# Expert weights in two large transfers, a four-deep ring for gathered rows, and 39 tiles instead of 40

**Profiler page.** How to read it: one execution, slowest core, us unless ns; L and a number is a source line. 1 busy time by engine, 2 the same in 40 slices (tenths; PEclk the granted TensorE clock), 3 DMA queues, 4 the chain that set the end, 5 groups by cost and what they waited for, 6 DMA issues and landing times.

```text
span 1062.0 us, 21712 instructions
## 1 busy us (share of the span) xinstructions
PE 933.2 (88%) x6240; PEld 770.7 (73%) x6241; DVE 577.1 (54%) x1258; ACT 412.2 (39%) x1026; POOL 469.1 (44%) x487
## 2 busy tenths in 40 slices
PE   2899989999899899998998617998998999999994
PEld 2677767667677677776777415887887888888883
DVE  5676775766757757667558732432333333343341
ACT  3555555564645545555543102221221222222220
POOL 4475665766756758667554850111111111111111
PEclk9999999999999999999988757998998999999998
DMA  6535555554656456455554587364754856461113
GB/s 197 170 117 162 172 203 185 173 178 142 214 178 216 151 172 218 165 170 199 182 174 159 190 290 237 79 206 128 220 160 116 246 141 166 106 190 30 26 19 94
DMA packets 82627, 173.67 MB, mean 164 GB/s; under 512 B 6984, under 2 KB 52104, under 8 KB 82568
## 3 DMA queue, kind: packets, MB, share of 16 engines
q1 hardware_dynamic: 68152, 157.51, 45.5%
q0 software_dynamic: 7296, 9.47, 5.1%
q10 hardware_dynamic: 7152, 6.35, 2.2%
HBM read 92.26 MB, written 83.15 MB: 165 GB/s over the span
## 4 chain that ended last, share of the span: by engine, by line
PE 64%; DMA 11%; DVE 10%; ACT 7%; issue 6%; SPq 0%; POOLq 0%; DVEq 0%; POOL 0%; ACTq 0%
PE psum L199 44%; DMA W<-split_weights 10%; ACT probs L688 6%; PE psum L1259 6%; PE psum L1247 5%; PE psum L1274 5%; DVE negmax L969 3%; PE psum L1369 3%; DVE oT L990 2%; DVE xin L869 1%; PE psum L1203 1%; DVE probsT L982 1%; DVE rinv L976 1%; DMA stage<-in_L_xattn_Wkv 1%; PE psum L1347 1%
## 5 line engine op out<-in xcount | busy, mean ns | idle before, releaser
L199 PE MATMUL psum<-W,xgT 128*128 x960 | 244.6, 412 | 12.6 <-issue 11.6
L199 PEld LDWEIGHTS psum<-W,xgT 128*128 128x128 f32 x960 | 185.4, 196 | 56.7 <-issue 14.1
L623 POOL DMA_INDIRECT x_scratch<-y_sb,y_row x40 | 62.4, 1561 | 357.5 <-DVE y_sb L1148 357.5
L568 POOL TENSOR_TENSOR probs<-probs,rinv 128x752 f32<-128x752 f32 x128 | 181.7, 1441 | 60.1 <-DVE rinv L976 59.7
L688 ACT ACTIVATE probs<-psum,negmax 128x376 f32<-128x376 f32 x256 | 145.0, 577 | 74.8 <-DVE negmax L969 74.8
L472 POOL TENSOR_TENSOR stage<-stage 128x1024 fp32r<-128x1024 f32 x46 | 109.4, 2378 | 105.3 <-ACT stage L674 105.3
L982 DVE COPY probsT<-psum 128x768 f32<-128x768 f32 x128 | 121.8, 951 | 48.0 <-PE psum L1259 47.6
L969 DVE TENSOR_REDUCE negmax<-psum 128x2 f32<-128x752 f32 x128 | 114.4, 935 | 46.5 <-PE psum L1247 45.5
L199 PEld LDWEIGHTS psum<-W,gT 128*128 128x128 f32 x960 | 115.2, 188 | 5.4 <-issue 1.9
L199 PE MATMUL psum<-W,gT 128*128 x960 | 116.1, 277 | 1.7 <-DVE gT L1135 1.7
L1142 DVE TENSOR_TENSOR g_sb<-psum,act_h 128x512 f32<-128x512 f32 x80 | 55.0, 687 | 105.7 <-PE psum L199 105.7
(11 more groups left out here) (147 smaller groups left out, 1133.5 us busy)
## 6 DMA issues: line engine op xcount, KB each, us to landing
split_weights<-stage SPq DMA_DIRECT2D x48, 1024.0 KB, 4.9
W<-split_weights SPq DMA_DIRECT2D x96, 512.0 KB, 4.7
stage<-in_L_ffn_w SPq DMA_DIRECT2D x48, 512.0 KB, 5.9
slot_rows<-filler SPq DMA_DIRECT2D x8, 2193.0 KB, 9.9
xg<-slot_rows ACTq DMA_DIRECT2D x40, 129.0 KB, 3.3
xin<-in_x SPq DMA_DIRECT2D x8, 256.0 KB, 3.5
stage<-in_L_xattn_Wkv SPq DMA_DIRECT2D x2, 1024.0 KB, 9.1
x<-in_x SPq DMA_DIRECT2D x8, 256.0 KB, 2.7
```

The lines of the kernel that those rows point to most:

```text
L199: ins = nc.tensor.matmul(outp, stationary(a), moving(b), start=first and n == 0, stop=last and n == 2, **kw)
L568: nc.gpsimd.tensor_tensor(both_heads, both_heads, rinv[:, q % 2, 2 * c:2 * c + 2].unsqueeze(2).broadcast_to([P, 2, NKV]), ALU.mult).then_i ...
L623: nc.gpsimd.indirect_dma_start(out=sum_dram, out_offset=bass.IndirectOffsetOnAxis(ap=y_row[:, par, :], axis=0), in_=y_sb[:, par, :], in_of ...
```

**Timings so far.**

| | before |
|---|---|
| time, median of 3 runs | 1054.61 us (1053.12 to 1055.4) |
| profiled execution, its own time | 1063.79 us |
| its span in the trace | 1062.0 us |
| TensorE matmul busy | 933.2 us (88%) |
| VectorE, GpSimd, ScalarE busy | 577.1, 469.1, 412.2 us |
| mean granted TensorE clock | 0.955 |
| granted clock in 660 to 720 us; 720 to 740 us; 860 to 1020 us | 1.00; 0.83; 1.00 |
| TensorE matmuls busy in 620 to 640 us | 0.00 us |
| tiles of 128 rows | 40 |
| median landing of a 512 KB weight transfer | 4.7 us |

**Computes.**

```python
def _L0_ffn_ref(x, gate_w, w1, w3, w2):           # x: 8 x 256 tokens of 256; F = 1024, E = 8
    logits = jnp.einsum('btd,de->bte', x, gate_w)
    probs = jax.nn.softmax(logits, axis=-1)
    expert_weights, expert_indices = jax.lax.top_k(probs, 2)
    expert_weights = expert_weights / expert_weights.sum(-1, keepdims=True)
    out = jnp.zeros_like(x)
    for i in range(E):
        wi = jnp.where(expert_indices == i, expert_weights, 0.0).sum(-1)
        h = jax.nn.silu(jnp.einsum('btd,df->btf', x, w1[i])) * jnp.einsum('btd,df->btf', x, w3[i])
        out = out + jnp.einsum('btf,fd->btd', h, w2[i]) * wi[..., None]
    return out

x = x + _L0_xattn_ref(ctx_1024, _layernorm(x), ...)   # 16 heads of 64, 8 batches
x = x + _L0_ffn_ref(_layernorm(x), ...)
```

**Change tried.** Each expert's weights come in two transfers of 3 MB, issued together without a wait between them. The first expert's are issued before the last raw piece of the last expert is read, once the last q and k projections are done; the attention's weight tiles change places with `stage` so that this half of `W` lies over `wv_s`, `wq_s` and `wk_s` alone. `xg` has four buffers, and rows are gathered three tiles ahead instead of two. The tile count goes from 40 to 39. The tile loop's body has four tiles instead of two.

```diff
-    TILES = (2 * B * NQ + E * P) // P
+    TILES = (2 * B * NQ + E * (P - 1)) // P
+    RING = 4
-    EXPERT_LOADED = 16 * PIECES
+    EXPERT_LOADED = 16
         attn = ExitStack()
+        wv_s = sb("wv_s", [P, 2, DC, INNER], fp32r, attn)
+        wq_s = sb("wq_s", [P, 2, DC, INNER], fp32r, attn)
+        wk_s = sb("wk_s", [P, 2, DC, INNER], fp32r, attn)
         stage = sb("stage", [P, 4, 2048], fp32, attn)
...
-        xg = sb("xg", [P, 2, ROW], fp32)
+        xg = sb("xg", [P, RING, ROW], fp32)
...
+            for t in range(RING - 1):
+                step(t, t, 0)
+            with eng.Fori(0, TILES // RING - 1) as i:
+                for r in range(RING):
+                    t = r + RING - 1
+                    step(RING * i + t, t % RING, i + t // RING)
+            for t in range(TILES - RING, TILES + 1):
+                step(t, t % RING, t // RING)
...
-            def through_dram(e):
+            def through_dram(e, before_last=None):
                 sp.dma_start(xs_tiles[:, bass.ds(e * REGION, REGION), :], filler_rows(REGION)).then_inc(xs_filled, 16)
                 for n in range(PIECES):
+                    if n == PIECES - 2 and before_last:
+                        before_last()
                     if n < PIECES - 1:
                         load_raw(e, n + 1)
...
             def load_expert(e, par):
-                for n in range(PIECES):
-                    for a in range(2):
-                        wait(sp, weights_loaded[a], 16 * (e * PIECES + n))
-                        sp.sem_inc(turns_taken, 1)
-                        cols = slice(n * PW, (n + 1) * PW)
-                        sp.dma_start(W[:, par, a, cols].bitcast(fp32), w_dram[e, a, :, cols]).then_inc(weights_loaded[a], 16)
+                for a in range(2):
+                    wait(sp, weights_loaded[a], EXPERT_LOADED * e)
+                    sp.sem_inc(turns_taken, 1)
+                for a in range(2):
+                    sp.dma_start(W[:, par, a, :].bitcast(fp32), w_dram[e, a, :, :]).then_inc(weights_loaded[a], EXPERT_LOADED)
...
-            through_dram(B - 1)
+            def load_first_expert():
+                sp.wait_ge(proj_done, LAST_QK)
+                load_expert(0, 0)
+
+            through_dram(B - 1, load_first_expert)
             store_x1(B - 1)
             sp.wait_ge(split_stored, 16 * PIECES * E)
-            sp.wait_ge(proj_done, NEXT)
-            load_expert(0, 0)
             sp.wait_ge(x1_ready, QC * B)
             load_expert(1, 1)
...
-                    wait(act, xg_trans, t - 1)
-                    wait(act, weight_copied, t - 1)
+                    wait(act, xg_trans, t - RING + 1)
+                    wait(act, weight_copied, t - RING + 1)
...
-                if not (isinstance(t, int) and t + 2 >= TILES):
-                    load_slots(t + 2, par)
+                if not (isinstance(t, int) and t + RING - 1 >= TILES):
+                    load_slots(t + RING - 1, (r + RING - 1) % RING)
```

More of the change, by code:

```diff
@@ L66, in cross_attention_then_routed_ffn @@
     GROUPS = ((0, TOK // 2), (TOK // 2, TOK - QC), (TOK - QC, TOK))
-    assert E == B and TILES % 2 == 0 and QC == 2 and DC == 2 and KC == 3 and PAIRS == 8
+    assert E == B and TILES % RING == RING - 1 and QC == 2 and DC == 2 and KC == 3 and PAIRS == 8
     PIECES = 6
     PW = DC * F // 2
-    EXPERT_LOADED = 16 * PIECES
+    EXPERT_LOADED = 16
     PIECE_STEPS = (3, 5, 6, 7, 8, 9)
@@ L140, in cross_attention_then_routed_ffn @@
         split = stage[:, 1, :].bitcast(fp32r).rearrange("p (a w) -> p a w", a=2)
-        wk_s = sb("wk_s", [P, 2, DC, INNER], fp32r, attn)
-        wq_s = sb("wq_s", [P, 2, DC, INNER], fp32r, attn)
-        wv_s = sb("wv_s", [P, 2, DC, INNER], fp32r, attn)
         wo_s = sb("wo_s", [P, 2, PAIRS, D], fp32r, attn)
@@ L273, in step_items @@
             return numbered(start, wanted[q], b, batch_of)[0]
+        LAST_QK = max(n for q in range(3, PAIRS) for n, _, what, _ in sum(final_items(q)[0], []) if what in ("q", "k")) + 1
         NEXT, TURN = final_items(PAIRS + 1)[1]
@@ L332, in cross_attention_then_routed_ffn @@
         slots_ready = sem("slots_ready")
-        xg_loaded, xg_trans, xg_hi, xg_ready = [sem(f"xg_loaded{n}") for n in range(2)], sem("xg_trans"), sem("xg_hi"), sem("xg_ready")
+        xg_loaded, xg_trans, xg_hi, xg_ready = [sem(f"xg_loaded{n}") for n in range(RING)], sem("xg_trans"), sem("xg_hi"), sem("xg_ready")
         h_done, silu_done, g_done = sem("h_done"), sem("silu_done"), sem("g_done")
@@ L631, in _ @@
                 add_rows(2 * i + 1, 1)
+            add_rows(TILES - 1, (TILES - 1) % 2)
         @block.scalar
@@ L731, in xg_split, with load_slots @@
                                      ACT.Copy).then_inc(xg_hi, 1)
-            def load_slots(t, par):
+            def load_slots(t, r):
                 if tile_on(t):
-                    wait(act, xg_trans, t - 1)
-                    wait(act, weight_copied, t - 1)
+                    wait(act, xg_trans, t - RING + 1)
+                    wait(act, weight_copied, t - RING + 1)
                     row = act.value_load(tile_row[0:1, bass.ds(t, 1)], min_val=0, max_val=TABLE - 1)
-                    act.dma_start(xg[:, par, :], xs_rows[row]).then_inc(xg_loaded[par], 16)
+                    act.dma_start(xg[:, r, :], xs_rows[row]).then_inc(xg_loaded[r], 16)
             act.wait_ge(scattered[0], 16 * (TOK - QC + 2 * QC))
@@ L743, in _, with tile_step @@
             act.wait_ge(routed, 1)
-            load_slots(0, 0)
-            load_slots(1, 1)
+            for t in range(RING - 1):
+                load_slots(t, t)
             xg_split(0, 0)
-            def tile_step(t, par, u):
-                if not (isinstance(t, int) and t + 2 >= TILES):
-                    load_slots(t + 2, par)
+            def tile_step(t, r, u):
+                par = r % 2
+                if not (isinstance(t, int) and t + RING - 1 >= TILES):
+                    load_slots(t + RING - 1, (r + RING - 1) % RING)
                 if tile_on(t + 1):
@@ L1118, in xg_split, with copy_weight, tile_step @@
                                         xgT[:, par, 0, :, :], ALU.subtract).then_inc(xg_ready, 1)
-            def copy_weight(t, par):
+            def copy_weight(t, par, r):
                 wait(dve, y_copied, t - 1)
-                nc.vector.tensor_copy(weight[:, par, :], xg[:, par, D:ROW]).then_inc(weight_copied, 1)
+                nc.vector.tensor_copy(weight[:, par, :], xg[:, r, D:ROW]).then_inc(weight_copied, 1)
             xg_split(0, 0)
-            copy_weight(0, 0)
-            def tile_step(t, par, u):
+            copy_weight(0, 0, 0)
+            def tile_step(t, r, u):
+                par = r % 2
                 if tile_on(t + 1):
@@ L1150, in tile_step @@
                 if tile_on(t + 1):
-                    copy_weight(t + 1, 1 - par)
+                    copy_weight(t + 1, 1 - par, (r + 1) % RING)
             tile_steps(dve, tile_step)
@@ L1341, in _, with transpose_slots @@
             pe.wait_ge(routed, 1)
-            def transpose_slots(t, par, u):
-                pe.wait_ge(xg_loaded[par], 16 * (u + 1))
+            def transpose_slots(t, r, u):
+                pe.wait_ge(xg_loaded[r], 16 * (u + 1))
                 wait(pe, xg_ready, t)
                 for d in range(DC):
-                    ins = T.transpose(banks[7][:, d * P:(d + 1) * P], xg[:, par, d * P:(d + 1) * P], ident[:, :])
+                    ins = T.transpose(banks[7][:, d * P:(d + 1) * P], xg[:, r, d * P:(d + 1) * P], ident[:, :])
                 ins.then_inc(xg_trans, 1)
@@ L1382, in _, with tile_step @@
             transpose_slots(0, 0, 0)
-            def tile_step(t, par, u):
+            def tile_step(t, r, u):
+                par = r % 2
                 if tile_on(t + 1):
-                    transpose_slots(t + 1, 1 - par, u + par)
+                    transpose_slots(t + 1, (r + 1) % RING, u + (r + 1) // RING)
                 if tile_on(t - 1):
```

**Outcome.** Change in run time: -1.8%.

The changed kernel takes 1035.96 us (median of 4 runs, 1033.65 to 1036.38) against 1054.62 us of the kernel before: a ratio of 0.982 with a 95% interval of 0.9802 to 0.9838, 18.7 us less. The profiled execution took 1036.14 us, its span is 1034.4 us.

What follows compares the result with a forecast made beforehand. TensorE was taken to bound the expert part, broken only by late weights at expert switches. From 1054.6 us, about 29 us saved and 3 us lost gave about 1029 us, range 1021 to 1042 us.

Steps and rivals of the forecast that it cites:

- The dropped tile: Expert part, where TensorE sets the time at 9.43 us a tile: one tile of forty fewer saves 9.4 us.
- Late landings: Expert switches: two transfers in flight load in 21 to 24 us, under the 28.3 us cover; about 10 us idle go.
- Slow tiles behind the waits: Tile behind each of about four waits, 11.35 instead of 8.33 us: 2 to 3 us each, about 10 us saved.
- The first load ahead of the last raw piece and stores: End of attention, SyncE's queue: ScalarE waits until about 609 us, attention ends some 7 us later, mostly hidden behind GpSimd's scatters.
- The loss at the end of attention: End of attention: first expert's 6 MB queued ahead of the last raw piece and two stores costs 3 us net.
- The rival, adds slowed so far that tiles stretch: Expert loads: adds take some 14 us, two tiles per load stretch about 5 us, some 1086 us; chance of slower 0.05.
- The deeper row ring: Expert part: changes nothing by itself, as tiles didn't wait for rows there.

**Why the prediction was right, and where its terms were off.**

The main cause of the measured 18.7 us is in the tiles, in two nearly equal shares: one tile fewer, and expert weights that no longer land late. With 40 tiles put back alone, the kernel took 10.7 us more; with the loads of experts 2 to 7 put back in chained 512 KB pieces alone, it took 10.8 us more. A loss of 2 to 5 us at the end of the attention takes some of it back.

In the traces two lengths are compared. The front runs from the store of the last expert's fourth split piece to the first tile's first matmul with `W`, the tile part from there to the end. The kernel before was profiled twice, at 1063.79 and at 1058.86 us, and the second is nearer the timed median. Taken over it, the traces close the sum: the tile part went from 410.8 to 387.2 us, the front from 64.9 to 69.6, together -18.9 us.

- **The dropped tile, forecast at 9.4 us.** Right: with 40 tiles put back the tile part was 9.5 us longer.
- **Late landings, forecast at about 10 us of idle, by loads of 21 to 24 us under a cover of 28.3.** The forecast had TensorE wait at about four switches of expert for chained transfers that landed late. Right in mechanism and size: at four switches TensorE idled 9.7 us in the second execution of the kernel before and not at all after; what is left of waits before matmuls with `W`, 2.2 us (1.2 and 1.0), lies at the first tile, and the kernel before had as much there. The 21 to 24 us were an estimate without a working. The loads were faster: of two transfers of 3 MB in flight the later landed 17.6 to 19.1 us after its issue in the six loads of the tile part. The Trainium skill, "DMA: Bandwidth & Descriptors", section "Rules for kernel authors", advises 128 partitions and at least 1 MiB a transfer for bandwidth. The traces agree as far as they go: pieces of 512 KB, two in flight, needed about 30 us for 6 MB. The size of the pieces and the chain were only put back together, so how much is due to either is not shown.
- **Slow tiles behind the waits, forecast at about 10 us.** This is the step that was mis-sized. The tiles behind the waits took 10.14 to 11.37 us, against 8.34 at full clock, in the one execution that the forecast was read from, which at 1063.79 us was 9 us longer than the timed median. Profiled again, the same kernel had nearly the same waits and only 3.9 us of slower tiles instead of 9.7. What a stretch of lower clock costs behind a wait of 2 to 3 us differed by 5.8 us between two executions of one kernel; the granted clock of 720 to 740 us was 0.83 in the one and 0.91 in the other. That gap was visible before the prediction, in the profiled time beside the timed one.
- **The first load ahead of the last raw piece and stores, forecast to hold ScalarE until about 609 us and attention's end by 7 us, mostly hidden.** Right. ScalarE waited until 605.73 us, which is 608.5 on the clock of the trace before, since this execution reached that point 2.8 us earlier. The last rows' slots, which attention's end sets, were known 46.2 us after the store that opens the front, against 39.1 before. That this is hidden was shown by holding the second expert's load back until the first rows were transposed: ScalarE still waited 16.05 us, yet the front was 62.7 us, shorter than before the change.
- **The loss at the end of attention, forecast at 3 us.** It was 5.0 us in the trace of the changed kernel, and came another way than reckoned. Two more kernels with this same end of attention had fronts of 66.9 and 68.7 us, so one trace gives the loss to about 3 us, and the forecast size is not refuted. GpSimd stalled 11.1 us for scattered rows to land, against 0.6 before, and the last scatter was issued 10.7 us later. About 5.7 us came back, since both loads were through by then: the gathers were issued 3.5 us after the last scatter and the first rows transposed 2.3 us after that, where these two took 6.0 and 5.5 us before. The cause is the second expert's unbroken 6 MB, issued at 614.70 us among the scatters. With that load held until the first rows were transposed the kernel took 1030.68 us, a ratio of 0.975 instead of 0.982. Holding it only until the scatters had landed moved the collision to the gather of rows, 15.95 us for one of them, and the kernel took 1043.28 us. With no hold, but the first expert's load put back behind the attention, so that 12 MB ran in one piece beside the last scatter, it took 1045.49 us.
- **The rival, adds slowed so far that tiles stretch.** Half of it came true. GpSimd waited 96.2 us in 12 places for its own earlier adds, which it did nowhere before, and one landed after 13.4 us. But the tiles kept their 9.4 to 9.5 us: GpSimd still stood idle 227.4 us for want of a tile's results, so the adds had room to catch up.

The two misses, 6 us of slow tiles that a second execution of the same kernel did not have and 2 us in the front, cover the 7 us between the forecast 1029 and the measured 1035.96 us. That they sum so well is partly luck: the differences between kernels are good to about 4 us, and only one execution of the changed kernel and two of the kernel before were traced. Open remain about 4 us of the tile part. Besides the tile it lost 14.1 us, and the chained loads brought back 9.9. The 4 us lie at the same four switches: the waits there were 6.5 us with the chained loads put back and 9.7 in the kernel before, the slower tiles 2.6 and 3.9. The execution profiled with the chained loads put back took 1041.34 us, 5 us less than its timed median, so much of this may be chance. The deeper row ring and the loop of four tiles were not tried alone. The ring may matter beside unbroken loads, since a gather of rows then took 12.5 to 13.5 us, longer than a tile of 9.43 us; no run shows whether two buffers would have sufficed.

**What to carry to other kernels.**

Size a term from the trace only after setting the profiled time beside the timed median. Here the profiled execution was 9 us over it, and 6 of them were slowed tiles behind waits, which a second execution did not have. A large transfer needs its place in time chosen by what other queues must land beside it: here it belonged behind all the small transfers on the critical path, since moving it past the scatters alone handed the collision to the gathers and cost 7.8 us. And a worst-case tile count is worth a second look, as each tile of padding cost a whole step here, 9.5 us.

**What the runs showed of the hardware.**

Small transfers beside a large unbroken one on another queue landed many times later: a gather of 128 rows took 2.1 us by the median and 12 to 16 us beside a 6.29 MB load. The DMA view gives for the 6.29 MB load of the third expert 1728 packets in the kernel before (3.6 KB each, by division) and 288 after (21.8 KB each); the weight rows are 4 KB and 24 KB long. From the lines on gathered rows over the whole span, the changed kernel and then the one with the chained loads of experts 2 to 7 put back:

```profile
DMA to landing us min/median/max: 2.0/2.1/13.5
```

```profile
DMA to landing us min/median/max: 1.9/2.8/5.1
```

With chained loads the longest gather took 5.1 us here, and 6.1 and 7.4 in the two executions of the kernel before. In the changed kernel a gather took 12.5 to 13.5 us in the stretch of each of the six loads of the tile part and none took more than 3.4 between them, though the median fell. With the second expert's load held until the scatters had landed, four gathers shared their stretch with it (the DMA view of 632 to 652 us; then queue, packets, MB, share of 16 engines):

```profile
DMA packets 865, 6.83 MB, mean 341 GB/s; under 512 B 96, under 2 KB 608, under 8 KB 608
...
q1 hardware_dynamic: 288, 6.29, 77.0%
q10 hardware_dynamic: 576, 0.53, 7.7%
```

An estimate from these rows: each of the 16 engines has 18 packets of the load and 9 of each gather, and moves 341/16 = 21 GB/s, so 21.8 KB take about 1.0 us; a gather whose every packet waits for one of the load's needs some 9 us, and a second one behind it in its queue 18. Measured were 12.4 us from the first gather's issue to the first transposition and 15.95 us for the next rows. The Trainium skill, "DMA: Bandwidth & Descriptors", section "Queues, rings and completion order", says that each engine takes turns between its queues and drains a whole packet before it switches; the waits measured here fit that in size, though no view shows the turns themselves. That the length of the packets and not the unbroken issue is what hurts is only argued: no run has 24 KB rows in a chain, or 4 KB rows in one transfer.
